# A fused decoder layer: part of the attention's probabilities transposed by VectorE in blocks of 32, and another order of work

### What is the reference?

```python
x = layernorm(x + attn(x, W_Q, W_K, W_V, W_O))        # 16 heads of 128, causal
x = layernorm(x + xattn(x, ctx, Wq, Wkv_expand, Wout))   # 16 heads of 16, latent keys and values, causal
x = layernorm(x + ffn(x, U, V, W1, b1, W2, b2))       # 8 experts of rank 64, softmax gate

def attn(x, W_Q, W_K, W_V, W_O):
    q = einsum('bsd,hed->bhse', x, W_Q)
    k = einsum('bsd,hed->bhse', x, W_K)
    v = einsum('bsd,hed->bhse', x, W_V)
    scores = einsum('bhse,bhme->bhsm', q, k) / sqrt(128)
    pattern = softmax(where(causal, -1e9, scores))
    z = einsum('bhsm,bhme->bhse', pattern, v)
    return einsum('bhse,hde->bsd', z, W_O)

def xattn(q, latent_kv, Wq, Wkv_expand, Wout):
    qp = q @ Wq.T
    k, v = split(latent_kv @ Wkv_expand.T, 2)
    attn = softmax(where(causal, heads(qp) @ heads(k).T / 4, min))
    return (attn @ heads(v)) @ Wout.T

def ffn(x, U, V, W1, b1, W2, b2):
    alpha = softmax(relu(x @ W1 + b1) @ W2 + b2)
    vx = einsum('krd,bsd->bskr', V, x)
    return einsum('bsk,bskd->bsd', alpha, einsum('kdr,bskr->bskd', U, vx))
```

### What was edited?

The transposes of the probabilities of each group's first unit (units 0, 4, 8 and 12) leave TensorE. VectorE makes them in 32 x 32 blocks from `probn` straight into `pT`, in three steps (the blocks of columns 32 to 63, the upper left ones, the lower left ones into the upper right place), and ScalarE's copy `evac_pT` for these units goes. In a group's second unit `pv` now stands where the transposes stood, ahead of `scores`. To fit the transposed layout, `scores` puts two neighbouring batches on the two row halves in units 0, 4, 8, 12, and leaves them two apart, in the old places, in the others; it goes through the batches in rising order. `norm` waits for `pt_ready` instead of `t_ready`. In the tail, all four engines get another order of the same steps.

```diff
--- before.py
+++ after.py
@@ -20,6 +20,7 @@
 G = 4
 NG = NH // G
 SLOT = 64
+BLOCK = 32
 ROWS = SLOT + S
 PAIRS = NB // 2
 VT = PAIRS - 1
@@ -165,6 +166,7 @@
         exp_done, sum_done, recip_done, pn_ready = (
             sem("exp_done"), sem("sum_done"), sem("recip_done"), sem("pn_ready"))
         t_ready, pt_ready = sem("t_ready"), sem("pt_ready")
+        blocks_done, pT_zero = sem("blocks_done"), sem("pT_zero")
         z_ready, z_hi, z_lo = sem("z_ready"), sem("z_hi"), sem("z_lo")
         v_ready, v_evac, v_moved = sem("v_ready"), sem("v_evac"), sem("v_moved")
         o_ready, o_added = sem("o_ready"), sem("o_added")
@@ -385,7 +387,7 @@
 
                 pool.wait_ge(recip_done, s + 1)
                 if not first:
-                    pool.wait_ge(t_ready, s)
+                    pool.wait_ge(pt_ready, s)
                 pool.tensor_tensor(probn[0:ROWS, :, 0:S], prob[0:ROWS, :, 0:S],
                                    rinv[0:ROWS, :].unsqueeze(2).broadcast_to([ROWS, 8, S]),
                                    ALU.mult).then_inc(pn_ready, 1)
@@ -461,11 +463,12 @@
                 pool.tensor_tensor(rows, rows, rinv2[0:ROWS, p % 2, :].unsqueeze(2).broadcast_to([ROWS, XH, S]),
                                    ALU.mult).then_inc(pn2_ready, 1)
 
-            split_lo(K_, w1_cols, NG * G + 1)
             inverse_deviation(2)
             norm2(0)
             inverse_deviation(3)
             norm2(1)
+            split_lo(K_, w1_cols, NG * G + 1)
+            split_lo(O_, half(O_, 0), NG * 2 + 1)
             norm2(2)
             split_lo(V_, half(V_, 0), NG * 2 + 1)
             split_lo(V_, half(V_, 1), NG * 2 + 2)
@@ -474,11 +477,10 @@
             inverse_deviation(4)
             norm2(5)
             norm2(6)
-            split_lo(O_, half(O_, 0), NG * 2 + 1)
             inverse_deviation(5)
             norm2(7)
+            inverse_deviation(6)
             split_lo(O_, half(O_, 1), NG * 2 + 2)
-            inverse_deviation(6)
             inverse_deviation(7)
             inverse_deviation(8)
             inverse_deviation(9)
@@ -512,9 +514,9 @@
                 dst = (qT, kT)[n % 2]
                 act.copy(dst[:, (n // 2) * HALF:(n // 2 + 1) * HALF], b_qk[n % 2][:, 0:HALF]).then_inc(qk_evac, 1)
 
-            def evac_pT(s):
-
-                act.wait_ge(t_ready, s + 1)
+            def evac_pT(g, i):
+
+                act.wait_ge(t_ready, g * (G - 1) + i)
                 act.copy(pT[0:ROWS, :, 0:S],
                          b_t[0:ROWS, :].rearrange("p (a m) -> p a m", m=SLOT)[:, :, 0:S]).then_inc(pt_ready, 1)
 
@@ -572,8 +574,10 @@
                     if begin:
                         for m in (Q_, K_):
                             split_hi(m, qk_cols(m, 1), w_landed(m, 0))
-                    else:
-                        evac_pT(s - 1)
+                    elif i == 0:
+                        evac_pT(g - 1, G - 1)
+                    elif i > 1:
+                        evac_pT(g, i - 1)
                     if i == 2:
                         split_hi(V_, half(V_, 1), w_landed(V_, g + 1))
                     if i == 3:
@@ -611,7 +615,7 @@
                 evac_qk(last, n)
                 if n < 2:
                     split_hi(n, qk_cols(n, G - 1), w_landed(n, NG - 1))
-            evac_pT(last - 1)
+            evac_pT(LAST - 1, G - 1)
             evac_z_hi(last - 1, G - 1)
             exp(last)
             for j in range(VT):
@@ -627,7 +631,6 @@
                 if n == 2:
                     act.wait_ge(o_ready, last)
                     split_hi(O_, half(O_, 0), w_landed(O_, NG - 1))
-            evac_pT(last)
             split_hi(O_, half(O_, 1), w_landed(O_, NG - 1))
             evac_z_hi_unit(last, 0)
             exp(last + 1)
@@ -635,7 +638,7 @@
             act.wait_ge(s_ready, last + 2)
             for n in range(4):
                 evac_qk(last + 2, n)
-            evac_pT(last + 1)
+            evac_pT(LAST, 1)
             evac_z_hi_unit(last + 1, 1)
             exp(last + 2)
 
@@ -701,16 +704,16 @@
             evac_qk(last + 3, 3)
             evac_xT(0, x1_low)
             evac_xT(1, x1_low)
-            split_hi(K_, w1_cols, w_landed(K_, NG))
-            evac_pT(last + 2)
+            evac_pT(LAST, 2)
             evac_q2(0)
             exp(last + 3)
             evac_q2(1)
             evac_z_hi_unit(last + 2, 2)
-            evac_pT(last + 3)
+            evac_pT(LAST, 3)
             evac_z_hi_unit(last + 3, 3)
             exp2(0)
             place_values(0)
+            split_hi(K_, w1_cols, w_landed(K_, NG))
             act.wait_ge(q2_ready, 2)
             split_hi(V_, half(V_, 0), w_landed(V_, NG))
             split_hi(V_, half(V_, 1), w_landed(V_, NG))
@@ -724,60 +727,60 @@
             evac_pT2(0)
             evac_q2(2)
             evac_xT(3, x1)
+            place_values(4)
+            act.wait_ge(o_ready, NG * 4)
+            split_hi(O_, half(O_, 0), w_landed(O_, NG))
+            exp2(2)
             evac_z2(0)
-            place_values(4)
-            exp2(2)
+            evac_q2(3)
             place_values(5)
-            evac_q2(3)
+            split_hi(O_, half(O_, 1), w_landed(O_, NG))
+            evac_pT2(1)
             exp2(3)
-            evac_pT2(1)
             place_values(6)
             evac_z2(1)
+            evac_pT2(2)
             place_values(7)
-            evac_pT2(2)
+            evac_z2(2)
             exp2(4)
-            evac_z2(2)
+            exp2(5)
             evac_pT2(3)
-            exp2(5)
             evac_z2(3)
             evac_pT2(4)
             normalize(4)
-            exp2(6)
             evac_z2(4)
             evac_xT(4, x2)
-            evac_pT2(5)
-            act.wait_ge(o_ready, NG * 4)
-            split_hi(O_, half(O_, 0), w_landed(O_, NG))
+            exp2(6)
+            exp2(7)
             act.wait_ge(d_small, 48)
             relu(0)
+            evac_pT2(5)
             evac_z2(5)
             evac_pT2(6)
-            exp2(7)
             normalize(5)
             evac_z2(6)
             logits_exp(0)
-            split_hi(O_, half(O_, 1), w_landed(O_, NG))
+            evac_pT2(7)
             evac_xT(5, x2)
-            evac_pT2(7)
+            evac_z2(7)
             relu(1)
+            normalize(6)
             evac_avT(0)
-            evac_z2(7)
-            normalize(6)
             logits_exp(1)
+            evac_xT(6, x2)
             evac_avT(1)
-            evac_xT(6, x2)
+            normalize(7)
             relu(2)
-            normalize(7)
             evac_avT(2)
+            evac_avT(3)
             logits_exp(2)
             evac_xT(7, x2)
-            evac_avT(3)
             relu(3)
             evac_avT(4)
             logits_exp(3)
             evac_avT(5)
+            evac_avT(6)
             normalize(8)
-            evac_avT(6)
             normalize(9)
             normalize(10)
 
@@ -831,6 +834,23 @@
                 dve.tensor_reduce(rs[0:ROWS, :], prob[0:ROWS, :, 0:S], AX_X, ALU.add).then_inc(sum_done, 1)
                 dve.wait_ge(sum_done, s + 1)
                 dve.reciprocal(rinv[0:ROWS, :], rs[0:ROWS, :]).then_inc(recip_done, 1)
+
+            def transposes(s, g):
+                dve.wait_ge(pn_ready, s + 1)
+                if isinstance(g, int) and g == 0:
+                    for r in range(2):
+                        dve.memset(pT[SLOT * r + BLOCK:SLOT * (r + 1), :, 0:BLOCK], 0.0).then_inc(pT_zero, 1)
+                else:
+                    dve.wait_ge(z_ready, s * 2)
+                dve.transpose(pT[:, :, BLOCK:SLOT], probn[:, :, BLOCK:SLOT]).then_inc(blocks_done, 1)
+                for r in range(2):
+                    upper = slice(SLOT * r, SLOT * r + BLOCK)
+                    dve.transpose(pT[upper, :, 0:BLOCK], probn[upper, :, 0:BLOCK])
+                dve.wait_ge(blocks_done, g + 1)
+                for r in range(2):
+                    upper, lower = slice(SLOT * r, SLOT * r + BLOCK), slice(SLOT * r + BLOCK, SLOT * (r + 1))
+                    ins = dve.transpose(pT[upper, :, BLOCK:SLOT], probn[lower, :, 0:BLOCK])
+                ins.then_inc(pt_ready, 1)
 
             def evac_z_lo(s, i):
                 for r in range(2):
@@ -886,10 +906,12 @@
                                               ALU.subtract).then_inc(ctx_lo, 1)
                     if first:
                         if begin:
+                            transposes(s, g)
                             dve.wait_ge(consts, 14)
                         for n in ctx_uses(i):
                             expand_keys(n)
                     if i == 0 and not first:
+                        transposes(s, g)
                         add_o(g - 1)
 
             group(0, first=True)
@@ -900,6 +922,7 @@
             center(last)
             row_sums(last)
             evac_z_lo(last - 1, G - 1)
+            transposes(last, LAST)
             add_o(LAST - 1)
             center(last + 1)
             row_sums(last + 1)
@@ -1028,7 +1051,7 @@
```

(85 more changed lines are left out.)

### What does the profiler show before the change?

How to read it: one execution, slowest core, us unless ns; L and a number is a source line. 1 busy time by engine, 2 the same in 40 slices (tenths; PEclk the granted TensorE clock), 3 DMA queues, 4 the chain that set the end, 5 groups by cost and what they waited for, 6 DMA issues and landing times.

```text
span 283.6 us, 8145 instructions
## 1 busy us (share of the span) xinstructions
PE 274.4 (97%) x3404; PEld 242.6 (86%) x3404; DVE 152.0 (54%) x316; ACT 150.0 (53%) x305; POOL 93.6 (33%) x114
## 2 busy tenths in 40 slices
PE   7989999999999999999999999999999998999993
PEld 3768999889999988999998899999898767889992
DVE  3565677711155441115554011555798999467675
ACT  3574676640267754035775403636569956753342
POOL 7514335610126621022662002412313674521003
PEclk9999999999999999999999999999999999999999
DMA  7822900440000161000014100200000000000012
GB/s 204 233 73 82 363 7 3 138 181 15 0 2 2 38 254 31 14 0 2 2 62 164 23 9 2 75 5 0 2 2 3 2 2 2 2 1 2 0 40 92
DMA packets 9459, 15.17 MB, mean 53 GB/s; under 512 B 3600, under 2 KB 6416, under 8 KB 9424
## 3 DMA queue, kind: packets, MB, share of 16 engines
q1 hardware_dynamic: 9280, 14.53, 15.9%
q10 hardware_dynamic: 144, 0.13, 0.1%
HBM read 12.82 MB, written 0.92 MB: 48 GB/s over the span
## 4 chain that ended last, share of the span: by engine, by line
PE 90%; DMA 3%; ACT 2%; DVE 1%; SPq 1%; issue 1%; POOL 0%; POOLq 0%
PE b_qk L1151 30%; PE b_vo L1151 29%; PE b_st L1225 5%; PE b_z L1242 5%; DMA raw<-weights 3%; PE b_st L1151 3%; PE b_st L1209 2%; PE b_z L1465 2%; PE b_qk L1423 2%; PE b_z L1258 2%; PE b_st L1434 2%; PE b_vo L1452 1%; PE b_vo L1391 1%; PE b_z L1151 1%; PE b_vo L1494 1%; PE b_qk L1417 1%
## 5 line engine op out<-in xcount | busy, mean ns | idle before, releaser
L513 ACT COPY qkT<-b_qk 128x448 f32<-128x448 f32 x64 | 34.0, 532 | 55.6 <-PE b_qk L1151 55.2
L396 POOL TENSOR_TENSOR w_l<-raw,w_h 128x256 fp32r<-128x256 f32 (+1 forms) x43 | 41.3, 976 | 48.6 <-ACT w_h L499 48.6
L1151 PE MATMUL b_qk<-xt_h,w_h 128*128 128x448 f32 x120 | 44.3, 369 | 0.0
L1151 PE MATMUL b_qk<-xt_l,w_h 128*128 128x448 f32 x120 | 43.6, 363 | 0.0
L1151 PE MATMUL b_qk<-xt_h,w_l 128*128 128x448 f32 x120 | 43.5, 363 | 0.0
L389 POOL TENSOR_TENSOR probs<-probs,rinv 120x448 f32<-120x448 f32 x16 | 15.1, 942 | 61.8 <-DVE rinv L833 61.8
L822 DVE TENSOR_TENSOR probs<-b_st,mask 120x448 f32<-120x448 f32 x16 | 10.0, 624 | 44.9 <-PE b_st L1225 44.9
L852 DVE TENSOR_TENSOR acc<-b_vo,acc 128x512 f32<-128x512 f32 (+1 forms) x16 | 10.0, 624 | 44.4 <-PE b_vo L1151 44.4
L1151 PE MATMUL b_vo<-w_h,z_h 128*128 128x256 f32 x112 | 31.7, 283 | 0.0
L1151 PE MATMUL b_vo<-w_h,z_l 128*128 128x256 f32 x112 | 31.3, 280 | 0.0
L1151 PE MATMUL b_vo<-w_l,z_h 128*128 128x256 f32 x112 | 31.3, 280 | 0.0
(11 more groups left out here) (182 smaller groups left out, 600.3 us busy)
## 6 DMA issues: line engine op xcount, KB each, us to landing
raw<-weights SPq DMA_DIRECT2D x17, 512.0 KB, 4.6
v<-v SPq DMA_DIRECT2D x56, 16.0 KB
acc<-x SPq DMA_DIRECT2D x1, 896.0 KB, 7.6
raw<-weights SPq DMA_DIRECT2D x2, 384.0 KB, 9.1
out<-acc SPq DMA_DIRECT2D x3, 256.0 KB, 2.2
ctx_raw<-ctxT SPq DMA_DIRECT2D x2, 238.0 KB, 8.8
xraw<-xT SPq DMA_DIRECT2D x2, 224.0 KB, 3.6
xraw<-xT SPq DMA_DIRECT2D x1, 448.0 KB, 5.1
```

Of the source, the lines that this page charges most:

```text
L396: pool.tensor_tensor(cols(w_l), cols(raw), cols(w_h).bitcast(F32), ALU.subtract).then_inc(w_lo[m], 1)
L513: act.copy(dst[:, (n // 2) * HALF:(n // 2 + 1) * HALF], b_qk[n % 2][:, 0:HALF]).then_inc(qk_evac, 1)
L1151: last = pe.matmul(out_, a, b, start=(start and n == 0), stop=(stop and n == len(steps) - 1), **kw)
```

### How long did it take before?

| | |
|---|---|
| time, median of 3 runs | 284.75 us (284.67 to 284.82) |
| profiled execution | 285.32 us, its span 283.6 us |
| PE busy | 274.4 us (97%), 3404 instructions |
| PE weight loads | 242.6 us (86%) |
| VectorE busy | 152.0 us (54%), 316 instructions |
| ScalarE busy | 150.0 us (53%), 305 instructions |
| GpSimd busy | 93.6 us (33%), 114 instructions |
| granted clock of TensorE | full in all 40 slices |
| chain that ended last | PE 90%, DMA 3%, ACT 2%, DVE 1% |

### What happened to the run time?

New time over old: 1.0084, so slower.

The changed kernel takes 287.37 us (287.32 to 287.54), the kernel before 284.78 us beside it: 2.6 us slower, ratio 1.0084 (95% interval 1.0066 to 1.0102).

What follows compares the result with a forecast made beforehand. TensorE was taken to bound the kernel, hardly waiting outside its start and end. From 284.75 us, 0.6 for the attention's groups and 0.3 for the tail came off: about 283.9 us, between 282.5 and 285.3.

Steps and rivals of the forecast that it cites:

- The four removed groups of transposes: Unit after each long unit: TensorE loses four transposes, 0.50 us each time, 2.0 us in all; VectorE, idle 9.12 us, takes them.
- The late scores make the copy late: Scores start 0.6 us later; ScalarE's copy of the next first query bank ends near 133.2, TensorE wants it at 132.6.
- The wait of 0.6 us: At the next unit's first query bank: TensorE, 0.5 us ahead, waits and restarts as before; three groups gain 0 to 0.1 each.
- the keys' products cover the wait: First group: the wait for the query bank is hidden behind the keys' products, a gain of 0.5 us.
- The new tail wins 0.3 us: Tail: reordering wins part of TensorE's waits of 1.0 and 0.5 us before two products, counted as 0.3 us.
- The strongest way to a slower kernel: Late scores cost over the 0.5 us saved in three units, tail opens half-microsecond waits: 285.6 us; chance of slower 0.22.

### Why was the prediction wrong?

It forecast 283.9 us, in a range of 282.5 to 285.3, by a gain of about 0.6 us in the attention's units and 0.3 in the tail. The kernel takes 287.37, 2.6 us more than before.

**The main cause** is that TensorE waits in each group's third unit for ScalarE's copy of the first query bank, which stands behind an exponential that is now late. In a group's second unit the scores follow the 1.08 us product with the values instead of the 0.50 us of transposes, so mask, maximum, subtraction and exponential all start 0.7 us later. In the third group the copy begins at 133.56 us, while TensorE issued its last possible matmul at 133.36 and the next at 134.12. With the copy alone put ahead of the exponential, and everything else as changed, the kernel took 0.9976 of the kernel before (0.9958 to 0.9993) instead of 1.0084, and the stretch from the first keys' product to the second attention's first queries (the middle) fell from 178.22 to 175.58 us (175.72 before the change). Putting the scores ahead of the product again gave 1.0012 and 176.36 us.

Step by step:

- *The four removed groups of transposes are worth 4 x 0.50 = 2.0 us, and VectorE can take them on.* Right. The second unit of a group fell from 7.36 to 6.99 us, VectorE's blocks took 2.1 us in time in which it was idle. But 0.13 of the 0.50 came back in the same unit. 0.09 of it lies between the last query-key matmul and what follows: the transposes' weights were loaded from 127.84 on, 0.20 us before their first matmul at 128.04, and those of the product only at its own start, after an idle time of 0.30.

```profile
127.84 0.55 PEld L1209 LDWEIGHTS b_st<-ident,probs 120*120 120x120 f32 x4
```

```profile
128.89 0.73 PEld L1265 LDWEIGHTS b_z<-pT,v 56*64 56x64 f32 x44 [0.30 <-issue]
```

  The Trainium skill, "TensorE: Matmul & The Clock Gate", Part 2, says that weight loads alone are pulled ahead of running matmuls, on conditions; the trace agrees that one load was early and the other not, and doesn't show which condition decides.

- *The late scores make the copy late, and TensorE waits 0.6 us for it.* Right in place, and in size for two groups: the gap was 133.36 to 134.12 for the usual 0.2, 0.56 us, and the restart cost another 0.1 (0.31 to the next matmul). In the first and the last group the gap was 0.79 and 0.77 us.

- *The wait of 0.6 us only gives back the 0.5 us saved, TensorE starts again where it did before, and three groups stand level or gain 0.1.* This is the step that failed. The forecast's own times, 133.2 for the end of the copy and 133.10 for the bank's next use before the change, already made it a loss of 0.1. Counted from the start of the group's second unit, the bank's next use came 0.25 us later than before (134.12 - 124.00 = 10.12 against 133.10 - 123.23 = 9.87). The scores started 0.67 us later and not 0.6, by the 0.09 above, and took 1.01 us for 0.97. The copy started 0.69 us later, and the slack before had been 0.47 (copy's end at 132.63, next use at 133.10). Another 0.05 us lies between the copy's end at 134.07 and the matmul, which the forecast had put at nothing. Behind the wait 0.33 us more came up to the end of the round: 0.17 for the restart and the stretched matmuls of the third unit (about 0.206 us apart instead of 0.200), 0.08 for the scores of the third and fourth units, 0.08 for stretched matmuls in the fourth. Together that is the loss of 0.6 us.

- *In the first group the keys' products cover the wait, so 0.5 us is gained there.* Wrong. The queries and keys of the third unit took 5.77 us there for 4.80, no less than elsewhere. ScalarE has two casts between the exponential and the copy in that group, as it had before the change, and they put the copy 0.6 us behind where it stands in the other groups; the 0.51 us of the keys' products did not even make up for those. Before the change the slack was only 0.29 us there (copy's end at 33.47, next use at 33.76).

- *The new tail wins 0.3 us.* Wrong, by little: 76.15 us before, 76.18 after, and 76.20 with the old order in the changed kernel. The two waits of TensorE that it was to shorten, 1.0 and 0.5 us, stayed.

- *The strongest way to a slower kernel named late scores and a tail with new waits, for 285.6 us.* Half of it came: the late scores did it alone, and by more.

The sum for the middle, over all four groups, from the starts of the blocks in the two traces: -2.0 for the transposes, +0.35 for the later start behind them, +0.5 for the scores (12 x 0.04), +3.5 for the third units' queries and keys, +0.15 for the fourth units': +2.5 us. With the copy put first the +3.5 is +0.9, so 2.6 us of it come from the late copy. Of the 0.9, 0.5 lie in the first group's third unit, where the next bank's copy is then late; in this kernel the terms add up to about -0.1 us. So of the 2.0 us of transposes, nearly all is spent elsewhere even without the waits.

**Open.** The distance between query-key matmuls of 448 columns was 0.200 us in every block behind the first unit in both traces of the kernel before, and 0.203 to 0.207 on the mean in several blocks of every kernel without the second unit's transposes, in other blocks from one kernel to the next. It is worth up to 0.15 us a block. In the changed kernel it adds up to 0.6 us, of which 0.2 lie ahead of the waits and only shorten them. Kernel before, then after, four neighbouring matmuls of the third unit:

```profile
131.10 0.36 PE L1151 MATMUL b_qk<-xt_l,w_h 128*128 128x448 f32 x1
131.30 0.36 PE L1151 MATMUL b_qk<-xt_h,w_h 128*128 128x448 f32 x1
131.50 0.36 PE L1151 MATMUL b_qk<-xt_h,w_l 128*128 128x448 f32 x1
131.70 0.36 PE L1151 MATMUL b_qk<-xt_l,w_h 128*128 128x448 f32 x1
```

```profile
131.50 0.37 PE L1174 MATMUL b_qk<-xt_l,w_h 128*128 128x448 f32 x1
131.71 0.36 PE L1174 MATMUL b_qk<-xt_h,w_h 128*128 128x448 f32 x1
131.91 0.37 PE L1174 MATMUL b_qk<-xt_h,w_l 128*128 128x448 f32 x1
132.12 0.36 PE L1174 MATMUL b_qk<-xt_l,w_h 128*128 128x448 f32 x1
```

The granted clock was 1.00 in both. The scores' order isn't the cause (with alternating scores even more blocks were stretched), nor is the wait on the copy (with the copy put first the stretch remained). What is, no run here shows: VectorE's transposes are in every kernel that has the stretch, TensorE's of the second unit in none, and the two were not tried apart. Each kernel but the one before has one trace only.

### What carries over to other kernels?

Work taken off the bottleneck engine may have been covering the latency of somebody's copy. Before you count it as gain, look for what runs beneath it, and follow the chain that now starts later through every engine's list up to the next buffer that the bottleneck reuses. If a copy that frees such a buffer stands behind an operation that waits, move it ahead: here that one step turned 1.0084 into 0.9976. Where a gain and the wait against it differ by a tenth of a microsecond, small terms decide (here the later load of weights, the slower scores, the 0.05 us behind the copy, the restart), so add them up, each from a row, before calling it level.

### What did the hardware show that was not expected?

- The same 24 matmuls of 448 columns, with a 128 x 128 weight load each, run either 0.200 us apart at full granted clock, or with distances that alternate, 0.204 and 0.209 us or 0.199 and 0.208. Most blocks keep one of the three, and a few go from one to another midway: with the copy put first, one block had 0.200 for its first half and then 0.199 and 0.208 in turn. The Trainium skill, "TensorE: Matmul & The Clock Gate", Part 2, "Back-to-back issue gap", gives N/2.4 + 2.5 ns for an isolated matmul, by which 448 columns would be an estimated 189 ns. The trace has 200 at best, and the measurement decides.
- Sixteen scores matmuls whose outputs alternate between the two partition halves took 0.97 us; in the order two and two they took 1.01.
- A break in TensorE's stream cost 0.1 us beyond the wait: 0.31 us from the first matmul behind the break to the next instead of 0.20. The first query-key matmul right behind the product with the values had the same 0.305 us, with no wait there.
- VectorE transposed 128 x 256 float32 in blocks of 32 in 0.45 us, and 32 x 256 in 0.41 to 0.44: a quarter of the partitions saves next to nothing.
